# Two-layer attention and MoE kernel: where SyncE loads the v weights, where GpSimd splits them, and how scatters and gathers are spread

**Profiler page.** One profiled execution on the slowest core, in us unless ns is written; L12 is line 12 of the kernel. 1 busy time (PEld: TensorE's weight loads), 2 busy tenths in 40 slices (PEclk: granted clock), 3 DMA queues, 4 the chain that ended last, 5 costly groups with the idle time before them and its releaser, 6 DMA issues.

```text
span 1068.0 us, 17106 instructions
## 1 busy us (share of the span) xinstructions
PE 895.7 (84%) x5280; PEld 621.0 (58%) x5280; DVE 637.6 (60%) x1179; ACT 422.1 (40%) x959; POOL 341.6 (32%) x333
## 2 busy tenths in 40 slices
PE   3797989868768768797997998899799899899675
PEld 2684444336546545565665675576576567557454
DVE  5687687735685545374564665557456466466652
ACT  3231566652211433254254444435325344343330
POOL 2330000010435476332233224323323322433582
PEclk9896599988788888898998999999899899899888
DMA  6640243210301023123322421422332242232122
GB/s 231 201 127 31 62 127 84 74 57 1 129 11 49 30 67 111 45 75 117 122 79 63 134 88 47 145 79 74 126 110 79 79 130 78 68 126 85 45 66 77
DMA packets 52773, 94.08 MB, mean 88 GB/s; under 512 B 6980, under 2 KB 27980, under 8 KB 52460
## 3 DMA queue, kind: packets, MB, share of 16 engines
q1 hardware_dynamic: 49660, 85.16, 25.1%
q0 software_dynamic: 3072, 8.39, 2.5%
HBM read 75.43 MB, written 24.78 MB: 94 GB/s over the span
## 4 chain that ended last, share of the span: by engine, by line
PE 40%; SPq 10%; DVE 8%; issue 8%; POOL 5%; DMA 2%; ACT 1%; DVEq 0%; POOLq 0%; ACTq 0%
PE bank L1837 9%; PE bank L1707 8%; SPq L1183 7%; PE bank L1757 6%; PE bank L1747 5%; PE bank L1729 4%; PE bank L1820 2%; PE bank L1861 2%; DVE d_neg_max L1410 2%; SPq L1187 1%; DMA d_slot_x<-slot_x 1%; POOL d_probs L1626 1%; DVE d_swap L1385 1%; POOL slot_x L1637 1%; PE bank L1873 1%
## 5 line engine op out<-in xcount | busy, mean ns | idle before, releaser
L1626 POOL TENSOR_SCALAR d_probs<-d_probs,d_row_inv 128x1024 f32<-128x1024 f32 (+7 forms) x128 | 98.1, 771 | 217.8 <-DVE d_row_inv L1415 216.5
L1267 ACT ACTIVATE d_probs<-bank,d_neg_max 128x1024 f32<-128x1024 f32 (+7 forms) x128 | 95.8, 752 | 107.2 <-DVE d_neg_max L1410 106.1
L1837 PE MATMUL bank<-d_pT,d_v 128*128 128x512 f32 (+3 forms) x384 | 134.7, 502 | 0.4 <-ACT d_pT L1314 0.4
L1410 DVE TENSOR_REDUCE d_neg_max<-bank 128x1 f32<-128x1024 f32 (+7 forms) x128 | 95.7, 752 | 61.8 <-PE bank L1760 61.0
L1314 ACT COPY d_pT<-bank 128x512 f32<-128x512 f32 x192 | 86.2, 488 | 81.5 <-PE bank L1820 81.5
L1837 PEld LDWEIGHTS bank<-d_pT,d_v 128*128 128x128 f32 x384 | 74.6, 197 | 61.8 <-issue 48.9
L1820 PE MATMUL bank<-ident,d_probs 128*128 128x128 f32 x576 | 93.4, 296 | 15.5 <-POOL d_probs L1626 7.8
L621 DVE TENSOR_REDUCE b_maxes<-bank 128x2 f32<-128x1024 f32 (+2 forms) x96 | 88.9, 949 | 22.1 <-PE bank L662 14.6
L1620 POOL TENSOR_TENSOR d_q_lo<-d_rot,d_q_hi 128x512 fp32r<-128x512 f32 x32 | 40.8, 1276 | 187.6 <-ACT d_q_hi L1263 187.5
L1757 PE MATMUL bank<-d_k_hi,d_q_hi 128*128 128x512 f32 x192 | 81.0, 422 | 16.6 <-POOL d_k_lo L1620 11.3
L1820 PEld LDWEIGHTS bank<-ident,d_probs 128*128 128x128 f32 x576 | 71.3, 152 | 35.1 <-POOL d_probs L1626 10.5
(11 more groups left out here) (276 smaller groups left out, 2028.8 us busy)
## 6 DMA issues: line engine op xcount, KB each, us to landing
d_expert_w<-in_expert_w SPq DMA_DIRECT2D x102, 320.0 KB, 3.2
d_slot_x<-slot_x SPq DMA_DIRECT2D x51, 128.0 KB, 3.0
slot_y<-d_slot_y SPq DMA_DIRECT2D x49, 128.0 KB, 3.3
qk_raw<-in_w_qk SPq DMA_DIRECT2D x16, 256.0 KB, 3.3
slot_x<-in_zeros SPq DMA_DIRECT2D x5, 768.0 KB, 5.8
slot_x<-in_zeros SPq DMA_DIRECT2D x3, 896.0 KB, 6.6
d_vw_raw<-in_w_v SPq DMA_DIRECT2D x9, 256.0 KB
q_stack<-a_part_hi SPq DMA_DIRECT2D x4, 512.0 KB, 5.1
```

The lines of the kernel that those rows point to most:

```text
L1267: nc.scalar.activation(probs[s % NP_][:, 0:width(s)], score_bank(s, width(s)), ACT.Exp, bias=neg_max[:, h.col(s)], accum_out=row_sum[:, h. ...
L1410: nc.vector.tensor_reduce(neg_max[:, h.col(s)], score_bank(s, width(s)), AX_X, ALU.max, negate=True).then_inc(maxed, 1)
L1626: nc.gpsimd.tensor_scalar(probs[s % NP_][:, 0:width(s)], probs[s % NP_][:, 0:width(s)], row_inv[:, h.col(s)], 1.0, ALU.mult, ALU.mult).the ...
L1837: last = nc.tensor.matmul(bank_of(h, "pv", n)[:, q:CH], v[:, j, h.hh, :], pT[c][:, j, q:CH], start=(j == 0), stop=(j == len(pieces) - 1))
```

**Starting point.**

| | us |
|---|---|
| median of 3 runs | 1071.04 (1064.38 to 1081.09) |
| profiled execution, its own time | 1069.76 |
| its span, first to last instruction | 1068.0 |
| PE busy | 895.7 (84%) |
| DVE busy | 637.6 (60%) |
| ACT busy | 422.1 (40%) |
| POOL busy | 341.6 (32%) |

**Reference program.**

```python
xn = _layernorm(x)                                        # x: 1024 tokens x 256
x = x + _L0_attn_ref(xn, ...) + _L0_ffn_ref(xn, ...)      # layer 0
xn = _layernorm(x)
x = x + _L1_attn_ref(xn, ...) + _L1_ffn_ref(xn, ...)      # layer 1
# layer 1 attention, 16 heads, each with q, k of 64 semantic + 64 rotary columns, v of 128
scores = g * sem_scores + (1.0 - g) * geo_scores          # causal
attn = jax.nn.softmax(scores); out = (attn @ v) @ wo
# layer 1 FFN: a shared expert of width 512 on all tokens, and 4 of 32 experts per token
routing_weights = softmax(x @ gate_w.T); topk_w, topk_idx = top_k(routing_weights, 4)
gu = x @ gu_w.T; h = silu(gate) * up; y = h @ dn_w.T      # expert width 96
out = shared_gate * shared_out + sum of w_e * y
```

**Change tried.** The split of the v weights moves on GpSimd from between S8 and S9 to behind S5, with S5 moved ahead of qk0, and the load of the next v weights moves on SyncE behind y3, in the first head of every round. The preface has 16 scatters in place of 8, eight of them among the splits of the shared expert's second half. Round 0 has ten in the first ten steps of its first head and six in the first six of its second. The last round has 20 gathers in its first head and 12 in the first seven steps of its second; DVE's first head has 12 sums, from its tenth step on, in place of 10 from its seventeenth.

```diff
     POOL_ORDER = [
-        "qkw S2 S3 S4 qk0 qk1 S5 S6 S7 qk2 qk3 S8 vw S9",
+        "qkw S2 S3 S4 S5 vw qk0 qk1 S6 S7 qk2 qk3 S8 S9",
         "qkw S2 S3 S4 S5 ow qk0 S6 qk1 qk2 S7 S8 qk3 S9",
     ]
     SP_ORDER = [
-        "ow x0 W0 y0 qkw x1 W1 y1 vw x2 W2 y2 x3 W3 y3",
+        "ow x0 W0 y0 qkw x1 W1 y1 x2 W2 y2 x3 W3 y3 vw",
         "x0 W0 y0 qkw x1 W1 y1 x2 W2 y2 x3 W3 y3",
     ]
...
-    PREFACE_SCATTERS, HEAD_SCATTERS = 8, 12
+    PREFACE_SCATTERS, HEAD_SCATTERS = 16, (10, 6)
...
         if h.kind == "first" and engine == "POOL":
-            found = spread(found, "sc", PREFACE_SCATTERS + h.hh * HEAD_SCATTERS, HEAD_SCATTERS)
+            busy = 10 if h.hh == 0 else 6
+            found = spread(found[:busy], "sc", PREFACE_SCATTERS + sum(HEAD_SCATTERS[:h.hh]), HEAD_SCATTERS[h.hh]) + found[busy:]
         if h.kind == "last" and engine == "POOL":
-            found = spread(found, "G", h.hh * 16, 16)
+            found = spread(found, "G", 0, 20) if h.hh == 0 else spread(found[:7], "G", 20, 12) + found[7:]
         if h.kind == "last" and engine == "DVE" and h.hh == 0:
-            found = found[:16] + spread(found[16:], "G", 0, 10)
+            found = found[:9] + spread(found[9:], "G", 0, 12)
         if h.kind == "last" and engine == "DVE" and h.hh == 1:
             first_out = found.index(("out", 0))
-            found = spread(found[:first_out], "G", 10, 22) + found[first_out:]
+            found = spread(found[:first_out], "G", 12, 20) + found[first_out:]
...
                     hidden_lo(t * NC + c, (t * NC + c) % 2, t % 2, c)
+                    if (t, c) == (ST // 2, 1) or (t, c) == (ST - 1, 0):
+                        for n in range(4):
+                            scatter((0 if t == ST // 2 else 4) + n)
...
-            for n in range(PREFACE_SCATTERS):
+            for n in range(8, PREFACE_SCATTERS):
                 scatter(n)
```

**Effect.** Faster: a run takes 6.6% less time than it did.

The changed kernel takes **999.8 us** (median of 4 executions, 996.3 to 1012.0) where the kernel before takes 1069.4 (4 executions beside it): a ratio of 0.934, with a 95% interval of 0.927 to 0.941. The forecast was 1000 us. The profiled execution took 1002.6 us, with a span of 1000.8 us. When the same program was run again later, the median was 997.0 us (6 executions, ratio 0.934, 0.929 to 0.938).

What follows compares the result with a forecast made beforehand. TensorE bounds the dense stretches; between them it waits for slot loads behind SyncE's wait for GpSimd's v split. Terms 54 + 14 + 3 = 71 off 1069.8 give 998.8, by the median about 1000 us; range 984 to 1026.

Steps and rivals of the forecast that it cites:

- Middle rounds: Six middle rounds: x2 no longer queued behind SyncE's wait for the v split; -54 us, bounds -60 and -42.
- A waits: Middle rounds: slot transposes' waits ended by DMA or late y stores vanish, 7.3 us a round, 0.5 allowed for lag.
- The clock: Middle rounds: 5.10 us at clock 0.57 behind the 4.3 us pause return to full clock, 2.2 us a round.
- GpSimd's move costs nothing: Middle rounds: S5 and `vw` ahead of qk0 fit GpSimd's idle time; cost nothing, cover 4.6 us.
- Preface and round 0 together: Preface +2.4 us, then waits for `qkw` and at X0 with their low clock go: -14 us, bounds -17 and -8.
- PE's S8: Round 0, first head: PE's S8 at 382.0 against 380.18, with 0.6 of the preface's 2.4 us absorbed.
- Last round: Last round: new places of gathers and sums give -3 us, bounds -10 and +6.
- the same to 0.4 less: Last round, first head: PE's 6.61 us wait before qk2 stays or falls by 0.4, extra gathers using idle time.
- the last head_lo split becomes the bound: End of last round: last gather near 1041, its sum done by 1045, so head_lo bounds `out0`; -2.8 us.
- The rival that the edges cost more than they give: Bunched scatters and gathers hold splits and contend with VectorE: edges 0 in place of -17, 1017 us; chance 0.10.
- no second chain took over in the middle: Rival, second head of middle rounds: another chain takes over, keeping 27 of the 54 us, 1027 us; chance 0.14.
- The contention between VectorE and GpSimd: Rotary additions against GpSimd's SBUF reads: 10 us if hit once a round; taken as nothing in the middle rounds.

Runs made afterwards that it cites:

- Experiment 5: The kernel before with GpSimd's `vw` split moved ahead of S8 instead of behind it, SyncE's order old: 1055.0 us, ratio 0.988.
- experiment 3: The kernel before with only SyncE's order changed (v load behind y3): 1014.0 us, ratio 0.946.
- experiment 4: The kernel before with only GpSimd's order changed (S5 and the v split ahead of qk0): 1001.4 and 1016.6 us.
- experiment 1: The kernel before with both new order strings, scatters and gathers in their old places: 1007.2 us, ratio 0.940.
- experiment 2: The changed kernel with both old order strings back, so only scatters, gathers and sums moved: 1062.0 us, ratio 0.989.
- Experiment 8: The changed kernel with scatters elsewhere: 12 in the preface, 6 and 4 in round 0's first head, 10 in its second: 1005.0 us, ratio 0.943.
- experiment 6: The changed kernel with the last round's gathers and their sums back in their old places: 995.9 us, ratio 0.932.
- experiment 7: The changed kernel, last round: first head's three q, k, k splits in one go, second head's six sums between the last two value units: 995.4 us, ratio 0.928.

**Why the prediction was right, and where it was not.**

**Middle rounds, -54 predicted, -60.2 measured** (from first to last A), just past the outer bound of -60. The mechanism held in each point: SyncE's wait for the split is gone, x2 is issued right behind y1, a round takes 78.5 us at clock 1.00. The terms, for one round:
- A waits of 7.3 less 0.5 allowed for what comes next, 6.8; measured 6.65 (PE's idle time 44.8 to 4.9 us over six). What came next is named in the after list: DVE's `d_slot_hT`, 3.7 us in five times, and 1.0 for `d_rot`, which was there before.
- The clock, 2.2; measured 3.4 (20.2 us of busy time over six). This is the mis-sized term. I had priced it by the 5.10 us at 0.57 behind the longest pause of one round, a window that ran on into full clock. These are windows of the kernel before: behind the pause of 4.36 us, behind that of 1.63 us in the same round, behind one of 1.84 us in the next round, and behind one of 4.45 us in the last:

```profile
575.62:580.70 5.08, 5.08 (x22) 3.75 (x23) 0.51 (x2) 1.41 (x4) 0.00 (x0) 0.51 0.28 76
597.27:602.30 5.03, 5.03 (x22) 3.06 (x23) 2.75 (x9) 2.84 (x9) 2.18 (x3) 1.00 0.33 107
...
686.40:689.80 3.40, 3.40 (x11) 2.49 (x8) 0.92 (x5) 2.84 (x9) 1.54 (x2) 0.50 0.45 124
...
929.04:935.60 6.56, 6.56 (x28) 4.87 (x30) 0.51 (x2) 1.41 (x4) 0.00 (x0) 0.50 0.43 140
```

So the missing 1.2 us a round are mostly clock in rounds that the prediction did not read. PE worked 4.9 to 6.6 us at 0.50 behind the long pause of each of the six rounds, once 3.4 us more behind a short one, and 1.8 us at the start of the stretch, behind X0's wait: 37.8 us in all, of which full clock saves half, 18.9 of the 20.2 us. The remaining 1.3 us stay open. Experiment 5 fits: there PE worked 28.5 us at the low clock, 9.3 less, and its busy time was 5.0 us less. In proportion, 8.9 us fewer waits brought 5.0 us of busy time there, 0.56 for one; over the whole change it is 20.2 for 39.9, 0.51 for one.

**GpSimd's move costs nothing: right**, with the 4.6 us of cover forecast. It is also not needed in the middle rounds (experiment 3), nor is SyncE's (experiment 4). I had read "`vw` near the end of one list and in the middle of the other" as one cause with two halves to be mended; either half is the whole of it. What GpSimd's order adds is in round 0: 162.8 with both orders, 167.0 with SyncE's alone.

**Preface, +2.4 predicted.** The steps fit: the last output units waited 1.7 us for the hidden split (1.6 forecast), and from the sixth hidden split to the first T it took 28.8 us instead of 26.2, so +2.6.

**Preface and round 0 together, -14 predicted, -11.7 measured.** X0's wait of 7.7 us is gone by the scatters (experiment 1, without them, still shows 7.7 us there). The wait for `qkw_lo` of 3.3 us is gone too: GpSimd's order alone brings it to 1.2 (experiment 1), the edges alone to nothing (experiment 2). The step that failed is PE's S8: forecast 1.8 us later than before, it came 3.3 us later (58.4 us behind the sixth hidden split, 389.05 less 330.69, against 55.0). The second of the two key splits stands behind scatters that fill GpSimd without a gap and started at 387.7, right behind one of them. (PE's next 4.95 us ran at a clock of 0.50, but so did the 5.02 us behind the shorter wait before.) Experiment 8 brings the waits for key splits from 6.0 to 2.3 us. (In the forecast's own sum there is a slip of 0.2 us: 3.3 and 1.5 less 1.8 is 3.0, not 3.2.)

**Last round, -3 predicted, -0.9 measured, which is within the spread of equal last rounds (116.6 to 118.0 and 117.5 to 119.5 us), and nothing by experiment 6.** Two steps failed. First, "the same to 0.4 less" for the key split's wait: it grew by 1.6 (from 6.61 to 8.22), because four more gathers do stand before it, and GpSimd has no idle stretch above 0.8 us from 916 to 944 us that could take them in. Second, "the last head_lo split becomes the bound: -2.8". The last gather was issued before the last head_lo, as forecast, but its sum was not done: the sums stand in VectorE's list by step and not by arrival, and four of them came behind that split, at 982.9. In experiment 7, where none stand behind, `out0` started at 981.01, ahead of the last head_lo at 981.91. So the split did not bound the start of `out0`; the last sums did.

That the total came out within a microsecond of the forecast is in part luck. Two errors had opposite signs: the middle gave 6.2 us more, the rest 4.4 less (12.6 for 17). And the stretches add up to 72.8 us for 71; the median of 999.8 became 997.0 in the second run. The rival that the edges cost more than they give was half right for the last round and wrong for the front. None of the others showed: no second chain took over in the middle (PE at 99%), and GpSimd's split held nothing. The contention between VectorE and GpSimd that I had costed at nothing did not grow. The longest of the 64 rotary additions takes 2206 ns (2345 before), and their total fell from 56.6 to 55.7 us. I had placed the long ones only in the heads with scatters or gathers; that was wrong, for the longest of the 46 in the middle stretch took 1634 ns before and 1651 after. One such stands at 570.04, beside GpSimd's split of the output weights at 569.86. The addition behind the moved `vw` split, at 536.78, took 0.69 us.

**What to carry to other kernels.**

When a queue stands at a wait in the middle of its list, ask first what stands behind it. Putting the step behind the urgent ones is worth as much as making what it waits for earlier, and needs no cover on the other engine. Pauses of TensorE cost here one and a half times their length, since busy time went with them through the clock: read idle time, busy time and clock of the whole stretch, not the row of one pause. Where an engine is full over a stretch, as GpSimd is in the last round, moving its work about shifts the waits from one place to another; what helps is to free the one operation that TensorE needs next, and to let the rest come where the engine would idle.

**What the runs showed that was not expected.**

- **Pauses of very different length were followed by the same low clock.** 14 matmuls after the 8.2 us pause ran 4.78 us at 0.51, the lower of the two levels (1.2 of 2.4 GHz), and after the 3.0 us pause at `out0` 15 matmuls took 4.07 us at 0.61, mostly that level. With the pause gone 27 went in 4.00 us at 1.00. The length of one pause does not decide it: one of 1.63 us was followed by 1.00, one of 1.84 us in the same kernel by 0.50 a microsecond later, and one of 1.65 us in experiment 5 by 0.51.
- **Layer 0, the same instructions in all kernels, took 273.7 to 291.0 us** to the first hidden split, at clocks of 0.87 (273.7), 0.84 (281.6) and 0.81 (291.0, experiment 4). That is up to 17 us, more than any effect of the edges studied here. A one per cent question on this kernel is settled by stretches of the trace, not by medians of a few executions: experiment 8's median is 5 us above the changed kernel's while its stretch is 3.8 us shorter. What makes layer 0 vary stays open.
